# One order of work in the causal heads, and other places for three pieces of the last mixture of experts

## What was changed

It has four parts. WARM goes from 22 to 17. In the causal heads, the third weighting (`d_weigh(gh, 2)`, counted from 0) and the middle late items come ahead of `scores(gh + 1, 2)` instead of behind it. In M, the late items from the second layer norm on stand one pair earlier: its statistics at pair 18 (behind `E_ln`), hat 20, turn 22, split and router 24, then `M_lang` 26, `M_best` 28, `M_gates` 32, `M_b2` 34 (before: 20, 22, 24, 26, 28, 30, 34, 36). And GpSimd's splits of the second weights of experts 0 to 7 stand at pairs 4, 8, 12, 22, 26, 36, 38, 42 in its list (before: 6, 10, 14, 18, 22, 26, 30, 34); what each split waits for stays as it is.

```diff
-WARM = 22
+WARM = 17
...
-M_AT = [*range(6, 32, 2), 34, 36]
-M_LATE = {2: M_CHAIN_ITEMS[1]} | dict(zip(M_AT, M_CHAIN_ITEMS[2:]))
+M_AT = [2, *range(6, 20, 2), 18, *range(20, 30, 2), 32, 34]
+M_LATE = {n: [item for at, items in zip(M_AT, M_CHAIN_ITEMS[1:]) if at == n for item in items] for n in M_AT}
+W2_AT = [4, 8, 12, 22, 26, 36, 38, 42]
...
             def m_pair(n):
 
-                u = n // NM - 1
-                if n % NM and 0 <= u < NE:
-                    return w2_split(u)
-                e = u - NE
+                if n in W2_AT:
+                    w2_split(W2_AT.index(n))
+                e = n // NM - 1 - NE
                 if n % NM or not 1 <= e <= NE - 2:
                     return
-                pool.wait_ge(y_added, u + 1)
+                pool.wait_ge(y_added, NE + e + 1)
...
                 d_weigh(gh, 1)
                 d_turn(gh, 3)
+                d_weigh(gh, 2)
+                follow(do, middle)
                 scores(gh + 1, 2) if more else follow(do, D_FILL[2])
-                follow(do, middle)
-                d_weigh(gh, 2)
                 scores(gh + 1, 3) if more else follow(do, D_FILL[3])
                 follow(do, end)
                 d_weigh(gh, 3)
```

## The program it belongs to

```python
def reference(x, ctx_1024, mask, ...):            # x: 2 x 512 x 128
    x = x + _L0_attn_ref(_layernorm(x), ...)      # A
    x = x + _L0_xattn_ref(ctx_1024, _layernorm(x), ...)   # X, 8 heads
    x = x + _L0_ffn_ref(_layernorm(x), ...)       # F
    x = x + _L1_attn_ref(_layernorm(x), ...)      # D, 8 causal heads
    x = x + _L1_xattn_ref(_layernorm(x), ctx_1024, ctx_1024, mask, ...)   # E
    x = x + _L1_ffn_ref(_layernorm(x), ...)       # M

def _L1_attn_ref(x, ...):
    scores = jnp.einsum('bhqd,bkd->bhqk', q, k) * scale
    scores = jnp.where(causal[None, None, :, :], scores, jnp.finfo(scores.dtype).min)
    probs = jax.nn.softmax(scores, axis=-1)
    attn = jnp.einsum('bhqk,bkd->bhqd', probs, v)
    out = jnp.transpose(attn, (0, 2, 1, 3)).reshape(Bsz, Tlen, NUM_HEADS * HEAD_DIM)
    return out @ Wo

def _L1_ffn_ref(x, ...):                          # 8 experts of 128 x 512 x 128, the best 2 are kept
    router_logits = x @ router_w.T + router_b + 0.1 * expert_weights
    router_probs = jax.nn.softmax(router_logits, axis=-1)
    top_p, top_i = jax.lax.top_k(router_probs, TOP_K)
    h = jax.nn.gelu(jnp.einsum('bsd,edh->bseh', x, w1) + b1, approximate=False)
    expert_out = jnp.einsum('bseh,ehd->bsed', h, w2) + b2
    return (top_p[..., None] * jnp.take_along_axis(expert_out, top_i[..., None], axis=2)).sum(axis=2)
```

## The kernel as it stood

| what | value |
|---|---|
| time, median of 3 runs | 506.16 us (504.23 to 507.34) |
| time of the profiled execution | 506.36 us |
| its span in the trace | 504.6 us |
| PE busy | 489.9 us (97% of the span) |
| PEld, DVE, ACT, POOL busy | 408.4, 347.7, 293.7, 186.2 us |
| chain that ended last, by engine | PE 79%, DVE 11%, ACT 4%, issue 3%, POOL 1% |
| PE busy in 275 to 332 us (heads of D) | 56.85 of 57.00 us |
| PE busy in 420 to 464 us (middle of M) | 39.57 of 44.00 us |

### Profiler output for the unedited kernel

The page is one execution under the profiler, slowest core; times in us unless marked ns, Lnnn a source line. Parts: engine busy times, 40 slices in busy tenths (PEclk is TensorE's granted clock), DMA queues, the critical chain, the costliest instruction groups (busy, mean ns, idle before and its releaser), DMA issues.

```text
span 504.6 us, 8872 instructions
## 1 busy us (share of the span) xinstructions
PE 489.9 (97%) x3026; PEld 408.4 (81%) x3026; DVE 347.7 (69%) x905; ACT 293.7 (58%) x617; POOL 186.2 (37%) x249
## 2 busy tenths in 40 slices
PE   8999999999999999999999999999999999798997
PEld 4888888989888888788887777787777888795885
DVE  5577878776788786733736776785787623857997
ACT  1446676755566666556455564556557456366773
POOL 4234333333543336511534655543320242530221
PEclk9999999999999999999999999999999999999999
DMA  8910000000000020002600011000000000001400
GB/s 216 304 40 1 3 0 2 1 1 1 1 0 2 2 69 26 1 1 73 191 0 22 22 43 44 0 2 1 2 0 2 2 0 1 1 0 36 134 21 22
DMA packets 18769, 16.28 MB, mean 32 GB/s; under 512 B 3067, under 2 KB 14621, under 8 KB 18725
## 3 DMA queue, kind: packets, MB, share of 16 engines
q1 hardware_dynamic: 18725, 15.71, 10.7%
HBM read 15.17 MB, written 0.54 MB: 31 GB/s over the span
## 4 chain that ended last, share of the span: by engine, by line
PE 79%; DVE 11%; ACT 4%; issue 3%; POOL 1%; DMA 1%; SPq 0%; ACTq 0%; DVEq 0%; POOLq 0%
PE psum L1467 68%; PE psum L1652 6%; PE psum L1698 3%; DVE pT_lo L1198 3%; ACT pT_hi L853 1%; DVE xhat L959 1%; DVE neg_max L1175 1%; PE psum L1478 1%; DMA F_b2e<-F_b2e_dram 1%; ACT probs L844 1%; DVE bn L948 0%; DVE x L1415 0%; ACT h_full L736 0%; POOL rstd L491 0%; DVE f_bias L1019 0%
## 5 line engine op out<-in xcount | busy, mean ns | idle before, releaser
L844 ACT ACTIVATE probs<-psum,neg_max 128x592 f32<-128x592 f32 (+4 forms) x128 | 82.2, 642 | 84.8 <-DVE neg_max L1175 84.5
L1175 DVE TENSOR_REDUCE neg_max<-psum 128x1 f32<-128x592 f32 (+4 forms) x128 | 79.9, 626 | 37.0 <-PE psum L1467 36.5
L535 POOL TENSOR_SCALAR probs<-probs,rdenom 128x589 f32<-128x589 f32 x64 | 48.8, 763 | 93.6 <-DVE rdenom L1192 93.6
L1467 PE MATMUL psum<-k_hi,q_hi 128*128 128x296 f32 (+1 forms) x192 | 70.5, 367 | 2.0 <-ACT probs L844 1.6
L1198 DVE TENSOR_TENSOR pT_lo<-psum,pT_hi 128x512 fp32r<-128x512 f32 (+1 forms) x80 | 53.1, 680 | 25.9 <-ACT pT_hi L853 25.6
L736 ACT ACTIVATE h_full<-psum,M_b 128x512 f32<-128x512 f32 x64 | 43.7, 688 | 32.6 <-PE psum L1467 28.3
L1467 PE MATMUL psum<-k_hi,q_lo 128*128 128x296 f32 (+1 forms) x192 | 58.9, 307 | 0.0
L1467 PE MATMUL psum<-k_lo,q_hi 128*128 128x296 f32 (+1 forms) x192 | 58.7, 306 | 0.0
L1467 PE MATMUL psum<-z_hi,w_hi 128*128 128x512 f32 x120 | 55.1, 460 | 0.9 <-ACT h_full L736 0.4
L853 ACT CAST pT_hi<-psum 128x512 fp32r<-128x512 f32 (+1 forms) x80 | 45.1, 585 | 9.5 <-PE psum L1652 9.5
L1467 PE MATMUL psum<-z_hi,w_lo 128*128 128x512 f32 x120 | 47.8, 398 | 0.0
(11 more groups left out here) (265 smaller groups left out, 1070.5 us busy)
## 6 DMA issues: line engine op xcount, KB each, us to landing
M_w<-M_w_dram SPq DMA_DIRECT2D x8, 256.0 KB, 2.6
g_bc<-g_rows SPq DMA_DIRECT2D x8, 256.0 KB, 3.8
F_W1e<-F_W1e_dram SPq DMA_DIRECT2D x4, 256.0 KB, 2.7
F_W2e<-F_W2e_dram SPq DMA_DIRECT2D x4, 256.0 KB, 2.9
x<-x_dram SPq DMA_DIRECT2D x2, 256.0 KB, 3.2
X_WqT<-X_WqT_dram SPq DMA_DIRECT2D x1, 512.0 KB, 7.2
X_WkT<-X_WkvT_dram SPq DMA_DIRECT2D x1, 512.0 KB, 8.6
X_WvT<-X_WkvT_dram SPq DMA_DIRECT2D x1, 512.0 KB, 5.1
```

The lines of the kernel that those rows point to most:

```text
L535: g.tensor_scalar(probs[hd.p][:, i, 0:S + C], probs[hd.p][:, i, 0:S + C], rdenom[:, hd.p, i:i + 1], 1.0, ALU.mult, ALU.mult).then_inc(prob ...
L844: a.activation(dst, src, ACT.Exp, bias=neg_max[:, hd.p, i:i + 1], accum_out=sums[:, hd.p, i:i + 1]).then_inc(exp_done, 1)
L1175: v.tensor_reduce(neg_max[:, hd.p, i:i + 1], scores, axes, ALU.max, negate=True).then_inc(max_ready, 1)
L1467: return nc.tensor.matmul(out, lhsT, rhs, start=start, stop=stop, skip_group_check=True)
```

## Timing with the edit

Run time went up by 1.2%.

The changed kernel is slower: 511.97 us (median of 4 runs, 510.86 to 512.58) against 506.28 us for the kernel before (median of 4, 504.23 to 507.34). That is +5.7 us, a ratio of 1.012 with a 95% interval of 1.0098 to 1.0142.

The account below looks back on a forecast made before the run. TensorE was taken to bound the causal heads almost by itself, with a second loop through VectorE and ScalarE as long. The terms 4.5 + 1.2 - 2.0 - 0.7 gave +3.0 us: 509 us predicted, range 503 to 513.

Parts of the forecast that it names:

- causal heads: longer loop through the third scores: Causal heads: the third maximum starts about 0.3 us later, with exponential, uT and projection following; some 15 heads, 4.5 us added.
- M: longer wait of TensorE for the last layer norm: M: splits 3 and 4 still collide; norm about 2 us earlier, TensorE 3.2 us earlier, so the wait grows 1.2 us.
- M: the granted clock behind that wait: M, behind the norm wait: no term in the sum; the slow clock was named only in the way to about 500 us.
- M: router and splits out of the way of the first halves: M, second entry's first halves: router's chain and a split leave; the 0.73 us wait and two followers go, 2 us.
- start: five warming matmuls fewer: Start: five of 22 warming matmuls go, the last at about 0.2 us each; first norm ready 0.9 us earlier: 0.7 us less.
- way to a faster kernel: Heads and M: unseen slack in the heads' loop, norm escapes the splits, no wait or slow clock: about 500 us.

## Review

### Why the prediction missed the size

The direction held and the range did, and so did the mechanisms that were named; the sum did not. It gave +3.0 us, the times give +5.7. Three steps failed. The sum has no term for the granted clock behind the longer wait in M (+1.2 us in the traces). It took a collision in M's second half to be gone that only moved to another place (-1.4 us instead of -2.0). And in the heads, where it is 0.9 us short, it holds nothing for their end, which lost 1.6 us. Outside the heads the sum was -1.5 us; with the old order of the heads put back in the changed kernel, the rest measured +0.9 us. Term by term, from the spans (middle column: what the prediction added up; last: what the two traces show):

| term | predicted us | traces us |
|---|---|---|
| causal heads: longer loop through the third scores | +4.5 | +5.4 |
| M: longer wait of TensorE for the last layer norm | +1.2 | +1.5 |
| M: the granted clock behind that wait | 0 | +1.2 |
| M: router and splits out of the way of the first halves | -2.0 | -1.4 |
| start: five warming matmuls fewer | -0.7 | -0.45 |
| sum | +3.0 | +6.2 |

**The main cause is the new order of the causal heads.** Put alone into the kernel before, it took the time from 505.5 to 511.3 us; with the old order alone put back in the changed kernel, 506.5 us were measured. TensorE does the same work in either order, 7.2 us for a plain head. But each head also closes a loop: scores of the next head, VectorE's maxima with a 1.12 us addition between the third and the fourth, the last exponential, ScalarE's copy of the weighted values (tile `uT`), and their projection on TensorE. That loop was already a little longer than 7.2 us (7.45), and the third weighting put ahead of the third scores lengthens it to 7.71. With the fourth maximum moved ahead of the addition on VectorE, and TensorE's order left as in the slow kernel, a head takes 7.21 us and the time is 506.5 us. So in the plain heads TensorE itself loses nothing by the new order, and the loop sets the pace.

**Heads, +4.5 predicted, +5.4 in the traces.** The step taken was that the third scores come about 0.65 us later, the third maximum behind them 0.3 us, and that each of some 15 heads grows by that 0.3 us. For the plain heads this was right: measured from the projection at a head's start, the third scores end 0.65 us later and the third maximum starts 0.27 us later (5.04 instead of 4.77 us), and a head takes 7.71 us instead of 7.45. But there are only seven such heads, 1.9 us together. What was left out: the late items called middle moved with the weighting. In four heads with such items the loss was 0.3 to 0.6 us each, 1.9 us together, and at the end of the heads a wait before M's first chunk grew from 0.25 to 1.20 us and one of 0.77 us for the router's gates came in, 1.6 us together in the last two heads. Two heads lost nothing; one of them has no addition between the maxima, and the estimate should have left it out. So the loop cost 3.8 us in eleven heads, as much as the waits for uT grew (from 1.1 to 4.9 us), and that 4.5 lies near 5.4 is in part luck: too many heads were counted, and the end of the heads was not. How much the middle items cost by themselves stays open; no run moved the weighting without them.

**The norm in M, +1.2 predicted, +2.7 with the clock.** The prediction said that the new places of GpSimd's splits do not keep them off the norm, because their waits are long met when the norm's statistics are done, and that TensorE would come to the norm 3.2 us (one pair) earlier and the norm itself only 2 us. Both hold: its four operations took 4.74 us again, beside four halves of two splits that fill 437.61 to 442.33 us, and the wait went from 2.63 to 4.13 us, 1.5 us more instead of 1.2, as the norm came only 1.7 us earlier. With splits 3 to 7 made to wait for the norm, its operations take 1.11 us and the kernel 506.2 us instead of 512.0. The step that failed is that the sum prices only the wait and puts the clock behind it at nothing, although the prediction names that slow clock in its way to a faster kernel. The longer stretch without matmuls was followed by some 6 us at a granted clock of 0.50, where before 440 to 443 us showed 0.52 and the next 3 us already 0.92. The same work behind the wait took 6.43 us instead of 5.26, and 3.67 us where the clock stayed at 1.00.

The Trainium skill (SBUF — State Buffer, section Who interferes with whom) says that VectorE in a two-port mode, which tensor_scalar can enter, contends with GpSimd: "Whoever issues first gets the shared pair for the whole instruction", and the other is blocked; and that a VectorE instruction with two inputs in SBUF contends with a GpSimd instruction that reads SBUF. The traces agree: 1.11 us free and 4.74 us beside the splits. In which mode these operations ran, no run shows. The multiplication of the last norm of layer E with its gains, which has two inputs in SBUF, took 1.46 us beside a split in the kernel before and 0.69 us after the change, which frees it.

**The halves, -2.0 predicted, -1.4 in the traces.** The prediction took a wait of TensorE for a low half of the second entry (0.73 us) and two that follow it to go, as the router's chain and one split leave these chunks. Of these waits, one of 0.27 us was left. But the split of expert 7, which had left them, came back later, now behind the first sum on GpSimd, and met the halves of the second entry there. Timeline of the changed kernel:

```profile
475.44 1.23 POOL L580 TENSOR_TENSOR w_hi<-M_w,consts 128x512 fp32r<-128x512 f32 x1
475.81 3.11 DVE L1369 TENSOR_TENSOR h_lo<-h_full,h_hi 128x512 fp32r<-128x512 f32 x2
```

Two low halves take 3.11 us instead of 1.29, and TensorE waits 0.73 us. By ScalarE's activations the changed kernel is 5.1 us behind the kernel before ahead of this place and 6.2 us behind it: some 2.5 us were won and 1.1 us lost again. A collision had been moved and not removed; the prediction counted only its leaving.

**The start, -0.7 predicted.** The estimate took about 0.2 us for each of the five warming matmuls left out, with the first layer norm ready 0.9 us before the last of them ends. The first projection came 0.86 us earlier in the changed kernel (9.17 instead of 10.03 us), and 0.45 us of it were left at the first causal head. But it can't be put down to the five matmuls: the kernel with only the heads changed has all 22, and its first projection began at 9.13 us. Over the six traces it began at 9.13 to 10.06 us with 22 and at 9.17 to 9.23 us with 17, and the first projection of the causal heads at 272.4 to 273.5 us with 22 and at 272.8 to 273.9 us with 17: at the heads no gain is left that stands out.

### What to carry to other kernels

On an engine that is 97% busy, look for a second loop that is just as long, and follow it through all engines before moving a piece of work: what stands in front of the first link of that loop can cost in every round, however well the engine stays filled. The cheap repair can lie on another engine, here one addition that needn't stand between two maxima. And a place in an in-order list says nothing of time if the waits at that place are long met: what kept the two engines apart here was a wait for the other's work. And a wait of an engine can cost more than its length, if the clock granted behind it is lower.

### What was not expected

The collision of GpSimd's splits with one layer norm could be read from the kernel before; that it costs so much more than its wait was not expected. From the changed kernel, keeping them apart took off 5.75 us. The traces show 3.6 us of wait (4.13 to 0.51) and 2.8 us of clock, less 0.6 us by which that execution was later from the start. In the kernel before the like waits were 2.63 us and 1.6 us; the repair was not tried there.

The pace of the warming matmuls changes at a time that differs between executions. They begin at 1.31 us in all of them, about 0.43 us apart, and then come about 0.2 us apart, from 6.7 us on in the kernel before and from 4.7 us on in the changed one. So 22 took 7.51 us there, and in the kernel with only the heads changed:

```profile
1.31 6.34 PE L1467 MATMUL psum<-warm 128*128 128x512 bf16 x22 [1.31 <-POOL warm L477]
```

A difference of a microsecond at the start of two single traces is within that spread. The granted clock of the windows showed 1.00 all the while, so it does not show this change of pace; the spacing of the matmuls does. What sets its time stays open.
